# First expert layer: order of the first gelu and the third weight split, and place of the own tokens' attention steps

## What was changed

Four things, all in the first expert layer. ScalarE's high part of the third expert's weights, `weights_high(2)`, goes from ahead of the first gelus to behind the first two of them. The own tokens' attention steps in the second chunk (transposes, key projection, query projection) go from behind the second product of expert steps 3, 4 and 5 to between the two products of steps 4, 5 and 6; ScalarE's and VectorE's parts of the transposed tokens move along. One filler more stands at the start. And three fillers are put ahead of the first gate logits, behind a wait for the first expert's high weights.

```diff
--- before.py
+++ after.py
@@ -47,7 +47,7 @@
 
 
 OWN_FIRST = HC + 1
-BUSY_FFN = 4, 12
+BUSY_FFN = 5, 12
 BUSY_LOGITS, BUSY_HIDDEN = 3, 2
 BUSY = {("max", 0, OWN_FIRST): 5, ("turn_xn", 1): 7, ("project", 1): 3, ("turn_max",): 6}
 BUSY |= {("max", 0, n): 2 for n in range(13, 16)} | {("max", 1, n): 1 if n % 4 else 3 for n in range(16)}
@@ -622,7 +622,7 @@
                         scale_result(i - LAG - 1)
                     if not first_chunk and e == LAG:
                         sum_result(i - LAG - 1)
-                    if first and last and e == 4:
+                    if first and last and e == 5:
                         dve.wait_ge(kept.xhi_ready, 1)
                         dve.tensor_tensor(xn_t[:, 1, part(0)], t_ps[:, :], xn_t[:, 0, part(0)].bitcast(F32),
                                           ALU.subtract).then_inc(t_drained, 1)
@@ -739,8 +739,6 @@
             act.wait_ge(shift_ready, 2)
             act.activation(e_logit[:, :, :], shifted[:, :, :], ACT.Exp).then_inc(exp_ready, 1)
             if first:
-                weights_high(2)
-
                 act.wait_ge(b_ready, 1)
 
             def body(k, first_chunk, last):
@@ -748,11 +746,13 @@
                     i = k * E + e
                     if not last and e == 2:
                         transposed_high(k + 1, t_use("xn", k))
-                    if first and last and e == 4:
-                        act.wait_ge(t_filled, t_use("att_xn", NCH) + 1)
-                        act.activation(xn_t[:, 0, part(0)], t_ps[:, :], ACT.Copy).then_inc(kept.xhi_ready, 1)
                     for n in range(UNITS):
                         gelu(k, e, n)
+                        if first and i == 0 and n == 0:
+                            weights_high(2)
+                        if first and last and (e, n) == (4, UNITS - 1):
+                            act.wait_ge(t_filled, t_use("att_xn", NCH) + 1)
+                            act.activation(xn_t[:, 0, part(0)], t_ps[:, :], ACT.Copy).then_inc(kept.xhi_ready, 1)
                         if i > 0:
                             hidden_high(i - 1, n)
                         if first_chunk and (e, n) == (GATE_AT, 0):
@@ -842,7 +842,9 @@
             if not first:
                 keep_busy(pe, h_ps[:, HC - 1, :], kept.w_hi[:, 0, 0:P], kept.w_hi[:, 0, 0:CH], BUSY_FFN[1])
             turn_xn(0, t_use("xn", -1))
-            keep_busy(pe, h_ps[:, 0, :], kept.w_hi[:, 0, 0:P], kept.w_hi[:, 0, 0:CH], 0 if first else BUSY_LOGITS)
+            if first:
+                pe.wait_ge(w_high_act, 1)
+            keep_busy(pe, h_ps[:, 0, :], kept.w_hi[:, 0, 0:P], kept.w_hi[:, 0, 0:CH], BUSY_LOGITS)
             logits(0, t_use("xn", -1))
             keep_busy(pe, h_ps[:, 0, :], kept.w_hi[:, 0, 0:P], kept.w_hi[:, 0, 0:CH], 0 if first else BUSY_HIDDEN)
             if first:
@@ -863,6 +865,18 @@
                         turn_gate(k + 1, t_use("gate", k))
                     if not first_chunk and e == LAG:
                         turn_result(k - 1)
+                    if first and last and e == 4:
+                        pe.wait_ge(kept.xn_ready, QT)
+                        turn(t_use("att_xn", NCH), lambda t: pe.transpose(t_ps[:, t * P:(t + 1) * P], kept.xn[:, t, :], ident))
+                    if first and last and e in (5, 6):
+                        m, what = ((KEY, "att_key"), (QUERY, "att_query"))[e - 5]
+                        pe.wait_ge(kept.att_w_split, 2)
+
+                        pe.wait_ge(t_drained, t_use(what, NCH))
+                        wait(pe, logit_read, NCH)
+                        wait(pe, swapped_read, e - 5)
+                        project(pe, kept, t_ps[:, :], m, 0).then_inc(t_filled, 1)
+                        project(pe, kept, g_bank[:, :], m + 2, 0).then_inc(swapped_filled, 1)
                     if i >= LAG:
                         second_product(i - LAG)
                     if not last and e == 1:
@@ -870,18 +884,6 @@
                     if not last and e == 3:
                         logit_bias(k + 1)
                         logits(k + 1, t_use("xn", k))
-                    if first and last and e == 3:
-                        pe.wait_ge(kept.xn_ready, QT)
-                        turn(t_use("att_xn", NCH), lambda t: pe.transpose(t_ps[:, t * P:(t + 1) * P], kept.xn[:, t, :], ident))
-                    if first and last and e in (4, 5):
-                        m, what = ((KEY, "att_key"), (QUERY, "att_query"))[e - 4]
-                        pe.wait_ge(kept.att_w_split, 2)
-
-                        pe.wait_ge(t_drained, t_use(what, NCH))
-                        wait(pe, logit_read, NCH)
-                        wait(pe, swapped_read, e - 4)
-                        project(pe, kept, t_ps[:, :], m, 0).then_inc(t_filled, 1)
-                        project(pe, kept, g_bank[:, :], m + 2, 0).then_inc(swapped_filled, 1)
 
             def own_maximum(n):
                 j, q = divmod(n, QT)
```

## The program it belongs to

```python
def _L0_ffn_ref(x, Wg, bg, W1, b1, W2, b2):
    gate_scores = jax.nn.softmax(x @ Wg + bg, axis=-1)
    topk_scores, topk_idx = jax.lax.top_k(gate_scores, TOP_K)
    topk_scores = topk_scores / (jnp.sum(topk_scores, axis=-1, keepdims=True) + 1e-08)
    combine_w = jnp.einsum('bsk,bske->bse', topk_scores, onehot)
    for e in range(NUM_EXPERTS):
        h = jax.nn.gelu(x @ W1[e] + b1[e])
        y = h @ W2[e] + b2[e]
        output = output + y * combine_w[..., e:e + 1]
    return output
x = x + 0.5 * _L0_ffn_ref(_layernorm(x), ...)
x = x + _L0_attn_ref(_layernorm(x), ...)   # 16 heads, rotary embedding on q and k
x = x + 0.5 * _L0_ffn_ref(_layernorm(x), ...)
```

## Where the time went without the edit

| what | before |
|---|---|
| median of 3 runs | 328.47 us (326.36 to 340.43) |
| the profiled execution | 326.51 us, its span 324.6 us |
| TensorE busy | 298.7 us (92%) |
| VectorE busy | 232.9 us (72%) |
| ScalarE busy | 194.2 us (60%) |
| mean granted TensorE clock, dies 0 and 1 | 0.957, 0.958 |

### Profiler output for the unedited kernel

The page is one execution under the profiler, slowest core; times in us unless marked ns, Lnnn a source line. Parts: engine busy times, 40 slices in busy tenths (PEclk is TensorE's granted clock), DMA queues, the critical chain, the costliest instruction groups (busy, mean ns, idle before and its releaser), DMA issues. The chain is left out here.

```text
span 324.6 us, 4006 instructions; the slowest of 8 cores (321.0 to 324.6 us)
## 1 busy us (share of the span) xinstructions
PE 298.7 (92%) x1352; PEld 204.0 (63%) x1352; DVE 232.9 (72%) x436; ACT 194.2 (60%) x285; POOL 31.4 (10%) x35
## 2 busy tenths in 40 slices
PE   7679999999797994999989999999998999999993
PEld 2458888788585863677845454645533367788872
DVE  3686999687556798835989989789842075376775
ACT  1679677867661831332046767557668904988770
POOL 2010080001000000807100001000101001000000
PEclk9959999999997997875999999999999999999999
DMA  4916814211300110001111000100000000141201
GB/s 121 286 60 100 296 46 137 56 45 32 67 33 15 29 36 2 24 16 35 36 27 36 0 15 24 37 0 0 2 1 0 2 1 0 36 130 61 36 0 34
DMA packets 14135, 15.55 MB, mean 48 GB/s; under 512 B 2019, under 2 KB 8716, under 8 KB 13988
## 3 DMA queue, kind: packets, MB, share of 16 engines
q1 hardware_dynamic: 14116, 15.31, 17.9%
HBM read 12.63 MB, written 0.31 MB: 40 GB/s over the span
## 5 line engine op out<-in xcount | busy, mean ns | idle before, releaser
L583 DVE TENSOR_TENSOR ffn_h_lo<-ffn_h,ffn_h_hi 128x1024 fp32r<-128x1024 f32 x48 | 58.6, 1224 | 34.4 <-ACT ffn_h_hi L725 34.2
L719 ACT ACTIVATE ffn_h<-ffn_h_ps,kept_b_col 128x512 f32<-128x512 f32 x96 | 61.2, 684 | 27.3 <-PE ffn_h_ps L99 27.2
L1284 ACT ACTIVATE kept_region<-attn_ring_ps 128x512 f32<-128x512 f32 x96 | 50.5, 606 | 41.3 <-PE attn_ring_ps L1383 41.0
L99 PE MATMUL ffn_h_ps<-kept_turned,kept_w_hi 128*128 128x512 f32 x192 | 67.2, 412 | 3.7 <-ACT ffn_h L719 3.7
L1150 DVE TENSOR_REDUCE kept_neg_max_part<-attn_ring_ps 128x1 f32<-128x512 f32 x96 | 59.8, 682 | 7.9 <-PE attn_ring_ps L1346 7.8
L725 ACT ACTIVATE ffn_h_hi<-ffn_h 128x1024 fp32r<-128x1024 f32 x48 | 50.6, 1057 | 1.0 <-PE ffn_y_ps L99 1.0
L99 PEld LDWEIGHTS ffn_h_ps<-kept_turned,kept_w_hi 128*128 128x128 f32 x192 | 37.8, 197 | 13.6 <-issue 4.1
L99 PE MATMUL ffn_h_ps<-kept_turned,kept_w_lo 128*128 128x512 f32 x96 | 39.3, 409 | 0.0
L99 PE MATMUL ffn_y_ps<-ffn_h_hi,kept_w_hi 128*128 128x512 f32 x96 | 38.4, 400 | 0.8 <-DVE ffn_h_lo L583 0.8
L99 PE MATMUL ffn_y_ps<-ffn_h_hi,kept_w_lo 128*128 128x512 f32 x96 | 38.0, 395 | 0.0
L99 PE MATMUL ffn_y_ps<-ffn_h_lo,kept_w_hi 128*128 128x512 f32 x96 | 37.9, 395 | 0.0
(11 more groups left out here) (161 smaller groups left out, 347.8 us busy)
## 6 DMA issues: line engine op xcount, KB each, us to landing
ffn_c_wide<-combine_weights SPq DMA_DIRECT2D x24, 256.0 KB, 3.9
kept_region<-in_W SPq DMA_DIRECT2D x16, 256.0 KB, 6.7
kept_rope<-in_rope SPq DMA_DIRECT2D x1, 1024.0 KB
kept_x_all<-in_x SPq DMA_DIRECT2D x2, 256.0 KB, 6.2
kept_turned<-kept_high_k SPq DMA_DIRECT2D x24, 16.0 KB
attn_key<-kept_high_k SPq DMA_DIRECT2D x24, 16.0 KB
kept_region<-in_W SPq DMA_DIRECT2D x1, 320.0 KB
kept_first_query<-kept_high_q SPq DMA_DIRECT2D x4, 64.0 KB, 2.1
```

Source lines behind the costliest of these rows:

```text
L99: ins = pe.matmul(out, lhs[a], rhs[b], start=start and n == 0, stop=stop and n == len(pairs) - 1)
L583: dve.tensor_tensor(h_lo[:, i % 2, c], h[:, i % H_RING, c], h_hi[:, i % 2, c].bitcast(F32), ALU.subtract).then_inc(lo_ready, 1)
L719: act.activation(h[:, i % H_RING, c, :], h_ps[:, c, :], ACT.Gelu_apprx_tanh, bias=kept.b_col[:, e * HC + c:e * HC + c + 1]).then_inc(gelu_ ...
L1284: act.activation(prob[:, k % 2, pair * PAIR + n, :], s_bank(g * EXPS + PAIR * p + n), ACT.Exp, scale=SCALE).then_inc(exp_done, 1)
```

## Expected

TensorE was taken as nearly always busy, losing time to a few idle stretches and the slow clock behind some. 0.5 + 1.93 + 2.32 + 1.7 = 6.45 us off 326.5 was given as about 320.3 us, range 317.5 to 324.0.

## On the chip

| | before | after |
|---|---|---|
| median | 327.42 us (325.95 to 340.43, 4 runs) | 318.42 us (317.7 to 318.65, 4 runs) |
| the profiled execution | 326.51 us | 318.58 us |
| its span | 324.6 us | 316.6 us |
| TensorE busy, instructions | 298.7 us, 1352 | 297.7 us, 1357 |
| granted clock, dies 0 and 1 | 0.957, 0.958 | 0.969, 0.967 |

A forecast was written before the change was run, and what follows sets the result against it.

The forecast's parts named there:

- the transposes' wait of 1.93 us for the normalised tokens: Second chunk: own tokens' transposes, moved behind the next expert's first product, find their input there or nearly; 1.93 us off.
- the query projection's wait of 2.32 us for the key rotation: Second chunk: the query projection, moved behind the next first product, no longer waits for VectorE's key rotation; 2.32 us off.
- 1.7 us of slow clock: Second chunk, after the query projection's wait: clock at 0.66 for 5 us should stay high without the wait; 1.7 us off.
- VectorE's rotations start only as much earlier as TensorE's waits get shorter: First expert layer's end, set by VectorE: rotations start as much earlier as TensorE does, so the gain is kept.
- the start gives 0.5 us: Layer's start: first gelu about 1 us sooner, but second chunk's transposes held by later normalisation; about 0.5 of 1.04 us left.
- the delay of VectorE's normalisation of the second chunk: Start: VectorE's subtraction for the third expert's weights starts about 1.7 us later, moving normalisation from 20.98 to about 22.7 us.
- The way to a slower kernel: Every hand-over: late VectorE keeps TensorE waiting, its clock falling again; 1.8 us of delay adds up, about 328.3 us; chance 0.03.

## Afterwards

### Why the prediction was right within its range, and where its sum was wrong

The change made the kernel faster by 2.6% (ratio 0.9736, 0.9682 to 0.979), to 318.42 us. The forecast was 320.3 us within 317.5 to 324.0, and it held a change within 2% (0.52) a little likelier than a gain of over 2% (0.45). Its sum took 6.45 us off 326.5, which is 320.06 and not 320.3; 8.0 came off the span. The waits and the clock were right. One term was missing (1.39 us) and one was counted that didn't come (0.5); that these two partly cancel is luck.

**The main cause.** In the second chunk, the later half of the first expert layer, TensorE, ScalarE and VectorE handed the own tokens' work to each other in a ring: VectorE's key rotation released TensorE's query projection, that stood ahead of the next first product, whose gelu (ScalarE), high part and low part (VectorE) stood ahead of VectorE's query rotation. One turn took 11.07 us where VectorE alone has 7.10 us to do. Ahead of it TensorE waited for the normalised own tokens and then did the key projection before the first product that the key rotation hung on. The change moved the transposes and the projections behind the next first product. That opened the ring: transposes, projections and first products no longer wait, and VectorE works through from rotation to rotation. The turn fell by 3.97 us and the stretch ahead of it, normalisation to key rotation, by 3.53. With the moves alone the kernel took 0.9744 of the time before, with the start alone 1.0062. From the own tokens' completion to the layer's end were 49.33 us and are 41.48 (medians of the cores).

**That the transposes' wait of 1.93 us for the normalised tokens goes: right, at 2.13.** With only the transposes moved, the stretch from normalisation to key rotation shrank from 15.15 us (median) to 13.02 on every core.

**That the query projection's wait of 2.32 us for the key rotation goes, and with it 1.7 us of slow clock: right, at 2.43 and 1.54.** The key to query stretch fell by 3.97 us (11.07 to 7.10). Ten matmuls with unread results in the wait, which leave the projection as far behind the key rotation as it was, brought it to 9.53: 1.54 us for the clock. The other 2.43 (9.53 down to VectorE's 7.10) are a remainder that no run measured by itself. The row of before gave the clock's price ahead of time: 0.66 for 5 us is 1.7 us. The Trainium skill, "TensorE: Matmul & The Clock Gate", Part 1, says that a monitor gates the array's clock between 1.2 and 2.4 GHz by how busy the array was of late. The trace agrees: behind the 2.32 us wait the clock was at its lower level (matmul after matmul 0.43 us apart instead of 0.23), and with the wait filled by matmuls nobody reads it stayed at 1.00.

**That VectorE's rotations start only as much earlier as TensorE's waits get shorter: wrong, and the term that the sum lacked.** They start 1.39 us sooner still. The key projection's six matmuls (1.4 us) stood ahead of a first product, and so ahead of all that VectorE needed for its rotation; moved behind the first product they are off that chain, though TensorE still does them. With the projections alone moved, and the transposes' wait as it was, normalise to key rotation fell from 15.15 to 13.76 us (medians of the cores); with the transposes moved as well it went from 13.02 to 11.62. The prediction counted idle time of TensorE and took the place of its busy time to be neutral, while the end of the layer was VectorE's.

**That the start gives 0.5 us: wrong, it gave nothing.** Here the high part of the third expert's weights went behind the first two gelus, and fillers were added. The first gelu did come sooner (5.45 us behind the start of the second expert's high part before, 4.49 after), and the delay of VectorE's normalisation of the second chunk was read rightly (1.66 us where 1.7 was forecast). But the sum took one core's trace for all: that core's first product ran at half clock, and its transposes came 12.7 us behind that high part, while four cores, whose clock was up from 19 us at the latest, had 10.4. The new order makes it 11.6 on seven of eight. With the reordering alone the kernel took 1.0012 of the time before (0.9976 to 1.0048), with the fillers too 1.0062 (1.0037 to 1.0086). In the full change this does no harm that can be seen: 0.9736 with it, 0.9744 without, each with an interval of 0.005 and more to both sides. The Trainium skill, "ScalarE: Activation LUTs", "What ACT_TABLE_LOAD costs", gives 1283 ns for a table load; the traces agree (1.28 us in both kernels). The load stands ahead of the first gelu either way, which is why only the 1.04 us of the high part could be moved.

**The account, by medians of the cores:** 2.13 (wait ahead of the transposes) + 1.39 (projection off the chain) + 2.43 (wait ahead of the query projection) + 1.54 (its clock) + 0.36 (query rotation to end, 17.09 to 16.73) = 7.85 us. The prediction had 1.93, 2.32 and 1.7 of these. The last term depends on whether the clock is still up when the layer's last transposes run: behind the same wait of 3.1 us they took 1.11 us on five cores before and on three after, 0.66 us on two and on four. It is not shown to be the change's doing.

**The way to a slower kernel** (VectorE stays behind at every hand-over, 328.3 us) didn't come about: behind the moves VectorE runs from the key rotation to the end of the query rotation without a wait and TensorE waits for nothing until the layer's last transposes.

**Left open:** why, with the same wait of about 2 us ahead of the transposes, the clock fell on some cores only: on one of eight before, on four with the changed start alone and on three with the reordering alone, but also on two and on two in the runs that left the start as it was (the projections alone moved; matmuls in the second wait).

### What to carry to other kernels

When engines hand work round in a ring, take the length of one turn (rotation to rotation here, 11.07 us) and compare it with the busy time of the engine that ends the stage (7.10 us): the difference, 3.97 us, is the prize. Here one engine's idle time and slow clock (2.32 and 1.7 us) came to nearly the same. What such a sum misses stood in the stretch ahead of the turn: work that stands ahead of the matmuls that feed the next engine counts with its busy time too (1.39 us), so put side work behind them. And read a start-up phase on all cores before a gain is counted there: the one core that the page shows may be one whose clock had fallen.

### What the runs showed of the hardware that was not expected

The same wait does not always cost the clock. Behind the wait of 2.32 us ahead of the query projection the granted clock fell on all eight cores in the kernel before and with the start changed alone (key to query 10.7 to 11.1 us), where the wait ahead of the transposes was there too. When only the transposes had been moved, it stayed at 1.00 on four of eight cores behind the same wait and fell on the others (0.50 on core 2). Behind the 1.93 us wait ahead of the transposes it fell on one core of eight before and on four with the start changed alone. Each fall behind a wait cost about 1.5 us on the chain (9.50 against 11.07 us). So a slow stretch seen on one core need not be there on the next, and a wait that is removed takes the risk with it: with both waits gone, the key to query stretch was 7.10 to 7.11 us on all cores.
